# Building the stacks of the queries' parts with transfers inside SBUF, in a two-lane decoder kernel on Trainium2

## What was changed

The 0/1 products (`x_sel`), their copies (`x_qs`) and the load of the 0/1 matrices go. In their place each part of the queries is written into its slots by DMA inside SBUF: 12 transfers per lane of 64 partitions by 512 bytes each, six (j = 0) issued by SyncE and six (j = 1) by ScalarE, each after the part that it moves. The order of the columns of the queries' weights changes with it, so that the 64 partitions of a group are adjacent. `x_max` waits for the twelve transfers. The turns of all engines are merged anew; TensorE's string has 104 fills in place of 83, and SyncE's runs its steps as 0, 1, 0, 0, 1, 1, 0, 1, 0, 1.

```diff
--- before.py
+++ after.py
...
@@ -70,7 +69,6 @@
     "choice_down": {"w2": NE0 * HID0},
     "linear": {"lqkv": 3 * P, "lout": P},
     "heads": {"wq1": P, "wv1": P, "wo1": P},
-    "select": {"sel": 3 * (NH // 2) * PAIR // 2},
     "mixture": {"wg": 32, "we1": NE1 * HID1, "we2": NE1 * HID1},
     "mixture_bias": {"b2": P},
 }
@@ -88,7 +86,7 @@
     "act": "m_xt_sb m_bc_sb m_dt_exp m_dt_ln m_u0 m_u1 m_tanh m_rd1 m_tz m_l0 m_l1 c_kt_sb "
            "x_k_sb x_k_h c_xt_sb c_q_sb c_exp0 c_exp1 c_ot_sb "
            "f_xt_sb f_gexp f_xi_sb1 f_act0 f_act1 f_wt_sb f_act2 f_act3 f_y_sb0 f_y_sb1 f_add_sb "
-           "l_xt_sb l_ek l_v l_eq l_at_sb x_xt_sb x_q_sb x_q_h x_qs1 x_qs0 x_qs2 x_qs3 x_sum x_at_sb "
+           "l_xt_sb l_ek l_v l_eq l_at_sb x_xt_sb x_q_sb x_q_h x_sum x_at_sb "
            "e_xt_sb e_tanh",
     "mamba_pe": "m_xt m_dt m_bc m_xs0 m_xs1 m_gram m_z m_xhr m_seg0 m_seg1 c_kt x_k m_yb0 m_yb1 m_out",
     "mamba_dve": "m_stats0 m_stats1 m_moments m_sq m_ms m_norm0 m_norm1 m_dt_sb m_dt_neg"
@@ -133,7 +131,6 @@
     "l_xt": (1, "l_xt_sb"), "l_kv": (1, "l_kf"), "l_q": (0, "l_qf"), "l_ctx": (2, "l_zm"), "l_num": (3, "l_att"),
     "l_at": (0, "l_at_sb"), "l_out": (1, "n3_res"),
     "x_xt": (2, "x_xt_sb"), "x_v": (3, "x_v_sb"), "x_q": (0, "x_q_sb"), "x_nmt": (0, "x_nm_l"),
-    "x_sel0": (0, "x_qs0"), "x_sel1": (1, "x_qs1"), "x_sel2": (2, "x_qs2"), "x_sel3": (3, "x_qs3"),
     "x_rows": (0, "x_att"), "x_at": (1, "x_at_sb"), "x_out": (2, "n4_res"),
     "e_xt": (1, "e_xt_sb"), "e_g": (3, "e_g_sb"), "e_ct": (2, "e_ct_sb"),
     "e_b2": (2, "e_acc0"),
@@ -144,18 +141,19 @@
 
 
 TURNS = {
-    "sp": "01100101",
+    "sp": "0100110101",
     "pe":
-        "00000eeeee10011fffff0110011000b0bbb1bbbb0111101100100cc01cc110cc0110c1ccccccccccccccc010c10d1000000h"
-        "hh10100100111100010000000110111111011001110111010ff0fffff1hh101001hhh1001010gg0gggg01110fff1110b1bb1"
-        "bb1bb01c0001000ff0ff10111011011ddd10dd101000000100011111011111101001110000011000110100100111111",
+        "00000eeeee1011110bbbbbbbbb0100000011ggg0111101100100cc01cc110cc0110c1ccccccccccccccc010c10d10000000h"
+        "0000101000100000011111110111111011001111011010ff0fffff1hh101001hhh1bbbbbb1bb1bbbbb00ggg11100ffffffff"
+        "ffffffff0fffff11bbbbb01cc01000010ff0fff01g0101111101001000100010000000100010101101110111000110011111"
+        "1111111111",
     "dve":
-        "0010010001010001011011100101101001100011010010100101101111010100110001100001101001101011100100010100"
-        "011111111100001111010101100001010101011101",
+        "0010010110001000011011100101101001100011010010100101101110011001110001100001101001101011101000100100"
+        "011111111100001010101001000101001101111111",
     "act":
-        "0000001010101011010011110011001101011100010011000101100101101101010000111111000000000111110111101000"
-        "101111010101",
-    "pool": "0001010110000111110101001101100101",
+        "0000001111011000010011111001001101011100000010011011100101101101000101111100000000010111111101001000"
+        "0111110111",
+    "pool": "0010011010000111110101001100110101",
 }
 
 
@@ -236,7 +234,6 @@
         w_bc = piece["bc"].rearrange("p (c n) -> p c n", c=2)
         w1 = piece["w1"].rearrange("p (e n) -> p e n", e=NE0)
         w2 = piece["w2"].rearrange("p (e f n) -> p e f n", e=NE0, f=FT0)
-        sel = wt["select"][:].bitcast(BF16).rearrange("p (n r c) -> p n r c", n=3, r=NH // 2)
         we1 = piece["we1"].rearrange("p (e n) -> p e n", e=NE1)
         we2 = piece["we2"].rearrange("p (e f n) -> p e f n", e=NE1, f=FT1)
 
@@ -326,6 +323,12 @@
 
             return (PTW, HTW)[n % 4 // 2][g][:, n % 2, :]
 
+        def stack_q(eng, g, part, j):
+
+            for slot in Q_SLOTS[part]:
+                first = 64 * j + HD * slot
+                eng.dma_start(QS[g][first:first + HD], QPART[part][g][64 * j:64 * j + 64, :]).then_inc(q_in[g], 16)
+
         def value_bank(n):
 
             return n % 3
@@ -373,6 +376,11 @@
                 kd = k_parts[g].rearrange("s (d j r) n -> (s d) j r n", d=HD, j=2)
                 for j in range(2):
                     sp.dma_start(KS[g][64 * j:64 * j + KROWS], kd[:, j]).then_inc(stack_in[g], 16)
+
+            def stack_queries(g):
+                for part, name in enumerate("hml"):
+                    sp.wait_ge(*at(g, f"x_q_{name}"))
+                    stack_q(sp, g, part, 0)
 
             def stack_shift(g):
 
@@ -396,10 +404,10 @@
             load_ctx(1)
             load_ctx_rows(0)
             load_ctx_rows(1)
-            for part in ("choice", "choice_down", "linear", "heads", "select", "mixture", "mixture_bias"):
+            for part in ("choice", "choice_down", "linear", "heads", "mixture", "mixture_bias"):
                 load_weights(part)
             run("sp", [
-                k_to_dram, stack_k, stack_shift, store,
+                k_to_dram, stack_k, stack_queries, stack_shift, store,
             ])
             for g in range(LANES):
                 sp.wait_ge(stored[g], 16 * GB)
@@ -718,25 +726,6 @@
                 pe.wait_ge(*at(g, "x_xt_sb"))
                 wide(g, 0, piece["wq1"], flat(T[g]), "x_q")
 
-            def x_sel(part):
-
-
-
-                def step(g):
-                    if part == 0:
-                        pe.wait_ge(*loaded("select"))
-                        pe.wait_ge(*at(g, "x_v_sb"))
-                    pe.wait_ge(*at(g, f"x_q_{'hml'[part]}"))
-                    for n, k in enumerate(STACK_BANKS):
-                        for r in range(2):
-                            last = mm(bank[g][k][0:PAIR, r * W:(r + 1) * W], sel[:, part, 2 * n + r, :],
-                                      QPART[part][g][:], start=(part == 0 and r == 0), stop=(part == 2),
-                                      skip_group_check=True)
-                        last_read[g, k] = at(g, f"x_qs{k}")
-                        if part == 2:
-                            last.then_inc(sig(f"x_sel{k}", g), 1)
-                return step
-
             def x_max(n):
 
                 b, s = n // 2, n % 2
@@ -744,9 +733,9 @@
                 def step(g):
                     if n == 0:
                         pe.wait_ge(stack_in[g], 16 * 2)
-                    if n < 2:
-                        for k in STACK_BANKS[2 * n:2 * n + 2]:
-                            pe.wait_ge(*at(g, f"x_qs{k}"))
+                        pe.wait_ge(q_in[g], 16 * 2 * sum(len(slots) for slots in Q_SLOTS))
+                    if n == 1:
+                        pe.wait_ge(*at(g, "x_v_sb"))
                     if n >= 2:
                         pe.wait_ge(counted["x_amax"][g], 2 * n - 2)
                     for m in range(4):
@@ -1465,14 +1454,10 @@
                 act.wait_ge(*at(g, "x_q_sb"))
                 act.activation(QPART[0][g][:], A03[g][:, 0, :], ACT.Copy).then_inc(sig("x_q_h", g), 1)
 
-            def x_qs(k):
-
-                n = STACK_BANKS.index(k)
-
-                def step(g):
-                    act.wait_ge(*at(g, f"x_sel{k}"))
-                    act.activation(QS[g][0:PAIR, 2 * n:2 * n + 2, :].rearrange("p r n -> p (r n)"),
-                                   bank[g][k][0:PAIR, :], ACT.Copy).then_inc(sig(f"x_qs{k}", g), 1)
+            def x_stack(part):
+                def step(g):
+                    act.wait_ge(*at(g, f"x_q_{'hml'[part]}"))
+                    stack_q(act, g, part, 1)
                 return step
 
             def x_p(n):
@@ -1522,7 +1507,7 @@
                 f_gathered, f_gelu(0), f_gelu(1), f_scatter, f_gelu(2), f_gelu(3), f_y(0), f_y(1),
                 move(lambda g: B16[g], 0, "f_add_sb", "f_add"),
                 move(t_of, 1, "l_xt_sb", "l_xt"), l_kexp, l_qexp, move(tile_of(3), 0, "l_at_sb", "l_at"),
-                move(t_of, 2, "x_xt_sb", "x_xt"), x_q, x_qs(1), x_qs(0), x_qs(2), x_qs(3),
+                move(t_of, 2, "x_xt_sb", "x_xt"), x_q, x_stack(0), x_stack(1), x_stack(2),
                 x_p(0), x_p(1), x_p(2), x_p(3), x_p(4), x_p(5), x_p(6), x_p(7),
                 x_sum, move(tile_of(3), 1, "x_at_sb", "x_at"),
                 e_xt,
@@ -1633,6 +1618,7 @@
 
 
     order = np.array([HD * (2 * r + j) + d for d in range(HD) for j in range(2) for r in range(NH // 2)])
+    q_order = np.array([HD * (2 * r + j) + d for j in range(2) for d in range(HD) for r in range(NH // 2)])
     n, c = np.arange(P)[:, None], np.arange(P)[None, :]
     constant = {
         "ident": n == c, "tri": n <= c, "strict": n > c, "head_mask": n // HD == c // HD,
@@ -1644,7 +1630,7 @@
         "normw": col(f["L0_attn_norm_w"]), "D2": np.repeat(f["L0_attn_D"], PD).reshape(NC, P).T,
         "taps": f["L0_attn_conv_w"].reshape(NC, P, TAPS).transpose(1, 0, 2).reshape(P, -1), "convb": f["L0_attn_conv_b"].reshape(NC, P).T,
         "dtb": gate_bias(f["L0_attn_dt_bias"]), "xbq0": col(f["L0_xattn_bq"]), "xbk0": col(f["L0_xattn_bk"]),
-        "xbq1": col(f["L1_xattn_bq"][order]), "xbk1": col(f["L1_xattn_bk"][order]), "bg": gate_bias(f["L1_ffn_bg"]),
```

(18 more changed lines are left out.)

## The program it belongs to

```python
def _L1_xattn_ref(query, key, value, Wq, bq, Wk, bk, Wv, bv, Wo, bo):
    q = (query @ Wq.T + bq).reshape(b, tq, NUM_HEADS, HEAD_DIM).transpose(0, 2, 1, 3)
    k = (key @ Wk.T + bk).reshape(b, tk, NUM_HEADS, HEAD_DIM).transpose(0, 2, 1, 3)
    v = (value @ Wv.T + bv).reshape(b, tk, NUM_HEADS, HEAD_DIM).transpose(0, 2, 1, 3)
    scores = jnp.einsum('bhqd,bhkd->bhqk', q, k) / np.sqrt(HEAD_DIM)
    attn = jax.nn.softmax(scores, axis=-1)
    out = jnp.einsum('bhqk,bhkd->bhqd', attn, v)
    return out.transpose(0, 2, 1, 3).reshape(b, tq, EMBED_DIM) @ Wo.T + bo

x = _layernorm(x + _L0_attn_ref(x, ...))    # state space layer
x = _layernorm(x + _L0_xattn_ref(x, ctx_1024, ...))
x = _layernorm(x + _L0_ffn_ref(x, ...))     # experts choose tokens
x = _layernorm(x + _L1_attn_ref(x, ...))    # linear attention
x = _layernorm(x + _L1_xattn_ref(x, ctx_1024, ctx_1024, ...))
x = _layernorm(x + _L1_ffn_ref(x, ...))     # 6 experts, top 2
```

## The kernel as it stood

| what | before |
|---|---|
| time, median of 3 runs | 151.73 us (151.72 to 151.84) |
| the profiled execution: its own time, span of its slowest core | 151.46 us, 149.6 us |
| TensorE matmuls busy, with the fill matmuls | 135.8 us (91%), x1216 |
| of these the fill matmuls (L426) | 24.1 us, x83 |
| VectorE busy | 93.8 us (63%) |
| ScalarE busy | 67.6 us (45%) |
| GpSimd busy | 29.6 us (20%) |
| load of the 0/1 matrices | 672 KB |
| SyncE's queue: issues of the four stacks of the keys (L375) | 1.71 us together |

### Its profile

One profiled execution on the slowest core, in us unless ns is written; L12 is line 12 of the kernel. 1 busy time (PEld: TensorE's weight loads), 2 busy tenths in 40 slices (PEclk: granted clock), 3 DMA queues, 4 the chain that ended last, 5 costly groups with the idle time before them and its releaser, 6 DMA issues.

```text
span 149.6 us, 3151 instructions; the slowest of 8 cores (148.3 to 149.6 us)
## 1 busy us (share of the span) xinstructions
PE 135.8 (91%) x1216; PEld 93.7 (63%) x1216; DVE 93.8 (63%) x323; ACT 67.6 (45%) x153; POOL 29.6 (20%) x50
## 2 busy tenths in 40 slices
PE   6999969988889899999999999999999999999960
PEld 2366635556455566687687478574546579889950
DVE  3469999676658776225555674998812548244782
ACT  3159958235240170714633154225869645852200
POOL 0422807475501202000300500400000110000011
PEclk9999996999999999999999999999999999999999
DMA  6779999995470000000000000000000000000002
GB/s 109 153 123 366 309 325 315 359 325 171 122 194 0 4 0 2 0 4 4 0 4 0 2 0 0 4 0 4 4 4 4 0 0 2 4 0 0 0 0 70
DMA packets 5046, 11.19 MB, mean 75 GB/s; under 512 B 546, under 2 KB 3816, under 8 KB 4648
## 3 DMA queue, kind: packets, MB, share of 16 engines
q1 hardware_dynamic: 5032, 11.00, 25.2%
HBM read 9.92 MB, written 1.05 MB: 73 GB/s over the span
## 4 chain that ended last, share of the span: by engine, by line
PE 64%; DVE 19%; ACT 8%; issue 5%; POOL 2%; POOLq 1%; DVEq 0%; ACTq 0%
PE bank L845 7%; PE bank L426 7%; PE bank L864 6%; PE bank L653 5%; PE bank L624 5%; PE bank L414 4%; DVE sm L906 4%; PE bank L433 3%; PE bank L732 3%; DVE A L971 3%; PE bank L636 3%; PE bank L438 2%; PE bank L797 2%; PE bank L451 2%; DVE sm L1000 2%
## 5 line engine op out<-in xcount | busy, mean ns | idle before, releaser
L1547 POOL TENSOR_TENSOR sm<-mv,neg_half 128x2 f32<-128x2 f32 x12 | 8.3, 694 | 85.8 <-DVE mv L914 85.8
L426 PE MATMUL bank<-warm 128*128 128x512 bf16 x83 | 24.1, 399 | 0.0
L1511 ACT ACTIVATE HF<-bank,w_shapes 128x256 f32<-128x256 f32 x24 | 10.1, 471 | 8.4 <-PE bank L864 4.5
L1346 ACT ACTIVATE A<-bank 128x256 f32<-128x256 f32 (+1 forms) x14 | 5.3, 382 | 16.3 <-PE bank L653 6.5
L845 PE MATMUL bank<-T,w_mixture 128*128 128x256 f32 x48 | 12.0, 385 | 0.1
L426 PEld LDWEIGHTS bank<-warm 128*128 128x128 bf16 x83 | 7.8, 104 | 6.2 <-issue 1.4
L906 DVE TENSOR_REDUCE sm<-bank 128x4 f32<-128x512 f32 (+2 forms) x20 | 11.1, 603 | 0.6 <-PE bank L549 0.5
L864 PEld LDWEIGHTS bank<-w_mixture,HF 128*128 128x128 f32 x96 | 11.3, 192 | 0.2
L864 PE MATMUL bank<-w_mixture,HF 128*128 128x128 f32 x96 | 11.4, 276 | 0.0
L930 DVE TENSOR_SCALAR X<-R,mv,sm 128x128 f32<-128x128 f32 x24 | 7.5, 356 | 5.4 <-POOL sm L1547 5.3
L1154 DVE COPY HID<-bank 128x512 f32<-128x512 f32 x8 | 5.4, 686 | 7.9 <-PE bank L636 7.9
(11 more groups left out here) (216 smaller groups left out, 268.3 us busy)
## 6 DMA issues: line engine op xcount, KB each, us to landing
w_choice<-in_w_choice SPq DMA_DIRECT2D x1, 2064.0 KB, 13.3
w_choice_down<-in_w_choice_down SPq DMA_DIRECT2D x1, 2048.0 KB, 18.5
w_mixture<-in_w_mixture SPq DMA_DIRECT2D x1, 1552.0 KB, 24.0
KS<-k_parts SPq DMA_DIRECT2D x4, 192.0 KB, 3.6
w_select<-in_w_select SPq DMA_DIRECT2D x1, 672.0 KB, 20.1
k_parts<-KPART SPq DMA_DIRECT2D x4, 128.0 KB, 4.5
w_cross<-in_w_cross SPq DMA_DIRECT2D x1, 384.0 KB, 9.2
A<-in_x SPq DMA_DIRECT2D x2, 128.0 KB, 3.5
```

What stands on the lines that cost most here:

```text
L426: mm(bank[g][k][:], dense[:, 0:P], dense, start=True, stop=True)
L1346: act.activation(dst(g), bank[g][k][0:rows, 0:cols], ACT.Identity if bias is not None else ACT.Copy, scale=scale, **kw).then_inc(sig(step, ...
L1511: act.activation(HFW[g][:, e % 4, f * W:(f + 1) * W], bank[g][e % 2][:, f * W:(f + 1) * W], ACT.Gelu, bias=piece["b1"][:, FT1 * e + f:FT1 ...
L1547: pool.tensor_tensor(sm[6][g][:, 0:GB], mv[g][:, :, 1], neg_half[:], ALU.pow)\
```

## Expected

It took a chain of waits, not TensorE's throughput, as the bound: lane 1's reductions end at 108.7 us, plus 40.5 behind them, a span of 149.2 against 149.6. It expected 151.4 us, range 149.8 to 153.2.

## Measured

The edit cost 2.4% of the run time.

| kernel | time, median | ratio to the kernel before, 95% interval |
|---|---|---|
| before | 151.78 us | |
| changed | 155.45 us | 1.024 (1.021 to 1.0269) |

The account below looks back on a forecast made before the run.

Parts of the forecast that it names:

- TensorE's stream stays as long as before, so only the waits in it decide.: On TensorE, 48 removed selection products (5.6 us) were to be balanced by 21 added fill matmuls (5.5 us).
- One issue takes 0.43 us, so the sixth of a queue leaves 2.2 us after the first begins.: Lane 1's query transfers: six issues per queue at 0.43 us each, beginning near 98.5, SyncE's sixth leaving at about 100.7 us.
- The start of lane 1's maxima moves by 1.3 us.: Lane 1's stack was to be whole between 102.9 and 104.3 us, likeliest 103.4, so its maxima start 1.3 us later.
- The last transfer lands about 2.2 us after its source, 3.6 at worst.: Transfers into lane 1's stack: a small one inside SBUF was read after 2.2 us; large key stacks took 3.6 us.
- Lane 0 loses little.: Lane 0's maxima were to start some 0.5 us later, its reductions no longer broken by lane 1's selections.
- 1.7 us is given back behind the reductions.: Behind lane 1's reductions: two lane 0 steps already done (about 0.9 us) and three fewer fills (0.8 us), leaving 40.5 us.
- The way to the other side: issues and small pieces take 2 us longer, fills cannot absorb it, 153.2 us.: Query transfers, strongest slower case: two-queue issues and 512-byte pieces cost 2 us more per lane; chance of slower 0.38.

## Review

### Why the prediction was wrong

The main cause: the stack of lane 1's queries, made by transfers, was whole later than TensorE's fills lasted. TensorE stood idle for 1.4 to 1.8 us before the first product that reads it, and on three of eight cores its clock then went from 2.4 to 1.2 GHz for part of the next 4 us (granted clock 0.57 to 0.63 from 104 to 108 us); the slowest core sets the time. With all the transfers still made, but the maxima products reading other data so that they need not wait, the kernel took 152.62 us for 155.45: 2.8 of the 3.7 us. A second wait, of 1.14 us, stood without fills before the gate products of the last mixture, where the new turns had put it, and three cores lost the clock behind it.

The loss can be followed in steps, from the changed kernel down to the new turns with the old products. All of these kernels have the new turns:

| kernel | time | step |
|---|---|---|
| transfers, as changed | 155.45 us | |
| the same, 8 fills before lane 1's first maxima product | 154.09 us | 1.4 us |
| the same, 11 more fills: 5 at the gates, 6 in two earlier waits | 152.94 us | 1.1 us |
| 0/1 products and copies in place of the transfers, 5 fills at the gates | 151.70 us | 1.2 us |

The first two steps change no work but fills, so 2.5 us are the clock. The third is what the transfers cost with the clock kept: ratio to the kernel before 1.0075 (1.0053 to 1.0098) with transfers, 1.0002 (0.9976 to 1.0028) with products. The last row is also as fast as the kernel before, so the new turns cost nothing with the clock kept. Without the five fills at the gates, the kernel with products took 153.21 us: there that wait costs 1.5 us. What it costs in the changed kernel alone was not measured; most of the step of 1.1 us is an estimate from this.

Point by point:

- *TensorE's stream stays as long as before, so only the waits in it decide.* Right for the stream: on a core that kept its clock it was busy for 134.1 us before and 133.8 after. What the sum left out is the step that failed most: a wait was priced at its length, and the clock had no term. Behind a wait of 1.8 us in which no fill ran, part of the matmuls ran at half the clock, and 19 fills that compute nothing, put into the waits, made the kernel 2.5 us faster. At the clock kept, the changed kernel's 152.94 us would lie inside the forecast's range. The Trainium skill, page "TensorE: Matmul & The Clock Gate", section "HAM oscillation — how this bites in real kernels", describes this: a wait for a transfer between bursts of matmuls, and the next burst begins cold. The trace agrees in kind, with 0.63 behind the wait on core 0 and 1.00 once it was filled. The waits in the Trainium skill's example are longer, about 3 to 5 us; here waits of 1.75 to 1.79 us were followed by the fall on three cores.
- *One issue takes 0.43 us, so the sixth of a queue leaves 2.2 us after the first begins.* Mis-sized. That price came from four stacks of the keys issued by SyncE alone. The 64-partition transfers inside SBUF took 0.61 to 0.77 us on SyncE and 0.62 to 1.19 us on ScalarE, and the sixth began 3.5 us after the first on a core with its clock. From the end of part h's copy to the first maxima product the forecast had 4.9 us; it was 6.1 us on a core with its clock, 6.5 on core 0, where 3.55 was needed before. With half as many transfers the stretch from the first issue to the product fell from 6.05 to 4.9 us.
- *The start of lane 1's maxima moves by 1.3 us.* On core 5 it moved by 2.2 us (100.66 to 102.84), although part h came 0.35 us sooner.
- *The last transfer lands about 2.2 us after its source, 3.6 at worst.* Right: 2.4 us from the start of its issue.
- *Lane 0 loses little.* By the number, about as said: its maxima came 0.75 us later on core 5 (91.86 to 92.61). But part h was ready 1.0 us sooner there (86.29 for 87.32), so the way from it to the maxima grew by 1.8 us, and the small loss is in part luck of the new turns. Not seen: ScalarE issued five transfers of lane 0 in a row, 3.7 us, before it could copy lane 1's rows of the linear attention, and TensorE waited 1.0 to 1.2 us for that copy.
- *1.7 us is given back behind the reductions.* On core 5 what follows the transposed maxima took 42.3 us before (106.03 to 148.3) and 41.9 after (108.22 to 150.1), so 0.4 us came back. The three fills fewer are there (nine, 2.63 us, and now six, 1.82 us). By its size, the wait of 1.14 us at the gates, behind a table load of ScalarE, would be most of the 1.3 us that are missing; no run took this wait away.
- *The way to the other side: issues and small pieces take 2 us longer, fills cannot absorb it, 153.2 us.* That happened in kind, with 1.2 us in place of 2 on a core with its clock, and with the waits filled the kernel took 152.94 us. It was ranked too low, and its price lacked the clock.

### What to carry to other kernels

Where fills bridge the waits of a merged schedule, a wait that outlasts them can cost more than its length: look at the granted clock of every core behind it, since the slowest core sets the time, and put fills in before judging the change. Price a row of small transfers by the pace of issues of the same shape on each queue, and count what the issuing engine's own next steps wait. When a change makes a queue free sooner, ask what it issues next and what that delays.

### What the runs showed of the hardware

- Issuing a transfer of 64 partitions by 512 bytes inside SBUF took 0.61 to 0.77 us of SyncE and 0.62 to 1.19 us of ScalarE, where four stacks of the keys from DRAM took 1.71 us together before the change. In the changed kernel two such stacks, issued right behind the queries' transfers, took 0.95 us together on core 5 and 1.31 us on core 0, so the shape is not all; what share the second queue has was not tested. Each core's two queues kept nearly the same pace side by side (3.91 and 4.14 us for six), and cores 0, 2, 4 and 6 were slower (4.1 and 4.4 to 4.5 us) than the odd ones in the same run.
- Behind a wait of TensorE for lane 1's stack, the clock stayed whole on cores 1, 3, 5 and 7 (1.38 us) and 4 (1.72 us) and fell on cores 0, 2 and 6 (1.75 to 1.79 us). The length alone does not decide: with half of the transfers, waits of 2.22 and 1.90 us left it whole on cores 2 and 3, where 2.05 and 2.07 us were followed by a fall on cores 1 and 0, and a wait of 1.14 us at the gates, the same on all eight cores, was followed by a fall on three of them.
- A transfer of 32 KB that ScalarE issued 0.5 us behind the first of two of 192 KB of SyncE's queue landed after 3.6 us on core 5, in place of 2.4 to 2.6. The Trainium skill, page "DMA: Bandwidth & Descriptors", section "Issuing engines are not separate DMA queues", says that a second issuing engine saves only the time of initiating. The run agrees so far: a transfer of ScalarE's queue landed later when SyncE's larger ones were ahead of it. That they held it is read from the order of the issues alone.
